# Causal mask of the diagonal exponents on TensorE instead of GpSimd, and attention contractions over 64 rows of each half

## The diff under test

The select on GpSimd is taken out, with its semaphore; what waited for it now waits for the exponential itself. In its place, the scores of a diagonal chunk stay open for accumulation, and two matmuls of 512 columns add the mask (0 or -1e30) to them, with the mask as stationary operand and the identity, repeated four times, as moving operand. The exponential then gives zero above the diagonal. GpSimd's clearing of the inverse in the first two steps waits for the exponential, where it stood behind the select before. The contractions of maxima and scores take rows 0 to 63 of each half in place of 48 and 50: the rows of `kall` from 48 to 63 are all ones now (16 rows loaded for each half in place of 2), and the other operand is zero in the rows that were not used before.

```diff
--- before.py
+++ after.py
@@ -107,7 +107,7 @@
             "ld_ps", "ld_sb", "v_ps", "v_sb", "dT_st",
 
             "k1_ld", "ka_ld0", "ka_ld1", "kb_ld", "q_ld0", "q_ld1", "max_lg", "max_red", "mx_ready", "mT_done", "qm_ready", "es_ready",
-            "e_lg", "exp_done", "av_done", "ed_masked", "ed_st0", "ed_st1", "x_ld0", "x_ld1",
+            "e_lg", "exp_done", "av_done", "ed_st0", "ed_st1", "x_ld0", "x_ld1",
             "r_done", "rT_sb", "rn_ps", "r_evac",
 
             "rdb_ready", "xb_ready", "zb_ready", "pool_link", "rn_ready", "z_ready", "px_done", "acur", "acc_done", "rr_ready",
@@ -153,7 +153,7 @@
         wrow = sb("wrow", [1, 3 * D], at=prep)
         brow = sb("brow", [1, 4, P], at=prep)
         wvp = sb("wvp", [1, 3, 4, D], BF16, at=prep)
-        onesk = sb("onesk", [2, S], BF16, at=prep)
+        onesk = sb("onesk", [HALF - KR, S], BF16, at=prep)
         wp = sb("wp", [P, 4, P], at=prep)
         bcol = sb("bcol", [P, 4], at=prep)
         cT = sb("cT", [P, B], at=prep)
@@ -460,8 +460,8 @@
                 ld(xin[:, b, :, :], x[b].rearrange("(i p) d -> p i d", p=P))
             sp.wait_ge(s["c_ready"], 2)
             for hh in range(2):
-                sp.dma_start(kall[64 * hh + KR:64 * hh + KR + 2, :, :, :].rearrange("p b g n -> p (b g) n"),
-                             onesk[:, :].unsqueeze(1).broadcast_to([2, B * G2, S])).then_inc(s["k1_ld"], 16)
+                sp.dma_start(kall[64 * hh + KR:64 * hh + HALF, :, :, :].rearrange("p b g n -> p (b g) n"),
+                             onesk[:, :].unsqueeze(1).broadcast_to([HALF - KR, B * G2, S])).then_inc(s["k1_ld"], 16)
 
             sp.wait_ge(s["wt_sb"], (24 + NCH) // 4)
             sp.dma_start(dT_d, dT[:, :, :]).then_inc(s["dT_st"], 16)
@@ -501,7 +501,7 @@
                     sp.wait_ge(s["qm_ready"], 2 * s_ + 2)
                     load_qa(s_ + 2)
                 for bb in range(2):
-                    sp.wait_ge(s["ed_masked"], 2 * s_ + bb + 1)
+                    sp.wait_ge(s["exp_done"], chunk(s_, bb, 1) + 1)
                     sp.dma_start(ed_d[edn(s_, bb)], ed[:, edn(s_, bb), :, :, :]).then_inc(s[ed_st[bb]], 16)
                 if s_ >= 2:
 
@@ -534,7 +534,6 @@
             nc.gpsimd.memset(a_all[:, :, :, :, :], 1.0).then_inc(s["c_ready"], 1)
             nc.gpsimd.memset(mx[:, :, :], 0.0).then_inc(s["c_ready"], 1)
             nc.gpsimd.memset(qa[:, :, :, :, :], 0.0).then_inc(s["c_ready"], 1)
-            zero = g.to_reg(0.0)
             n = [0]
 
             def lk(ins):
@@ -543,13 +542,9 @@
             def clear_inverse(ss):
                 if ss >= 2:
                     g.wait_ge(s["z_ready"], ss - 1)
+                else:
+                    wait_alone(g, "exp_done", chunk(ss, 1, 1) + 1, "passed_pool")
                 lk(nc.gpsimd.memset(zb[:, ss % 2, :, :], 0.0))
-
-            def mask(s_, bb):
-                wait_alone(g, "exp_done", chunk(s_, bb, 1) + 1, "passed_pool")
-                block_ed = ed[:, edn(s_, bb), :, :, :]
-                nc.gpsimd.affine_select(out=block_ed, in_=block_ed, compare_op=ALU.is_ge, fill=zero, base=0,
-                                        pattern=[[0, G2], [0, 2], [1, P]], channel_multiplier=-1).then_inc(s["ed_masked"], 1)
 
             def scaled(ss):
                 par = ss % 2
@@ -569,8 +564,6 @@
                 nc.gpsimd.tensor_tensor(to, to, rsb[:, par, :, :, 0:HD], ALU.add).then_inc(s["rn_ready"], 1)
 
             for s_ in range(STEPS):
-                mask(s_, 0)
-                mask(s_, 1)
                 clear_inverse(s_)
                 scaled(s_)
                 right_side(s_)
@@ -858,7 +851,7 @@
                 for m in range(count):
                     for hh in range(2):
                         place = to[:, hh * 512 + m * w:hh * 512 + (m + 1) * w]
-                        last = mm(place, qa[64 * hh:64 * hh + KR, par, bb, g0 + m, :], kall[64 * hh:64 * hh + KR, batch(s_, bb), g0 + m, c0:c0 + w],
+                        last = mm(place, qa[64 * hh:64 * hh + HALF, par, bb, g0 + m, :], kall[64 * hh:64 * hh + HALF, batch(s_, bb), g0 + m, c0:c0 + w],
                                   start=m == 0, stop=not last_block, skip_group_check=True)
                 if last_block:
                     for m in range(count):
@@ -873,9 +866,14 @@
                     pe.wait_ge(s["qm_ready"], 2 * s_ + bb + 1)
                 bank_free(pe, "e", which)
                 to = turn_bank("e", which)
+                diagonal = n < 2
                 for k, g2, hh, j in blocks(i, n):
-                    last = mm(to[:, k * P:(k + 1) * P], kall[64 * hh:64 * hh + KR + 2, batch(s_, bb), g2, j * P:(j + 1) * P],
-                              qm[64 * hh:64 * hh + KR + 2, par, bb, g2, :], start=True, stop=True)
+                    last = mm(to[:, k * P:(k + 1) * P], kall[64 * hh:64 * hh + HALF, batch(s_, bb), g2, j * P:(j + 1) * P],
+                              qm[64 * hh:64 * hh + HALF, par, bb, g2, :], start=k % 4 == 0 or not diagonal, stop=not diagonal, skip_group_check=diagonal)
+                if diagonal:
+                    for hh in range(2):
+                        last = mm(to[:, hh * 512:(hh + 1) * 512], maskb[:, :], identb[:, :].unsqueeze(1).broadcast_to([P, 4, P]),
+                                  start=False, stop=True, skip_group_check=True)
                 last.then_inc(s["e_lg"], 1)
 
             def sums_back(g_):
@@ -893,7 +891,7 @@
                 for s_, bb, n, ends in sums_at[g_]:
                     i = block_of(s_)
                     if n < 2:
-                        pe.wait_ge(s["ed_masked"], 2 * s_ + bb + 1)
+                        pe.wait_ge(s["exp_done"], chunk(s_, bb, 1) + 1)
                     else:
                         pe.wait_ge(s["exp_done"], chunk(s_, bb, n) + 1)
                     if (s_, bb, 0) not in started and (s_ or bb):
```

## The program it belongs to

```python
# 16 heads of 8 dimensions; q and k rotated, scale = 8 ** -0.5
logits = einsum('bhqd,bhkd->bhqk', q, k) * scale
probs = softmax(logits + causal_mask, axis=-1)
L = eye(s) - tril(probs, -1)
rhs = diagonal(probs)[..., None] * v
A = solve_triangular(L, rhs, lower=True)
attn_output = A.transpose(0, 2, 1, 3).reshape(b, s, 128)
return attn_output @ Wd.T + bd
```

## The kernel as it stood

| | before |
|---|---|
| median of 3 runs | 2015.76 us (2006.58 to 2024.3) |
| span of the profiled execution | 2014.4 us |
| TensorE matmul busy | 1527.8 us (76%) |
| VectorE busy | 1590.8 us (79%) |
| ScalarE busy | 571.9 us (28%) |
| GpSimd busy | 152.1 us (8%), of it 67.0 us in the 32 selects |
| chain that ended last | VectorE 46%, TensorE 41% |
| mean granted TensorE clock | 0.718 of full speed |

### Profiler output for the unedited kernel

The page is one execution under the profiler, slowest core; times in us unless marked ns, Lnnn a source line. Parts: engine busy times, 40 slices in busy tenths (PEclk is TensorE's granted clock), DMA queues, the critical chain, the costliest instruction groups (busy, mean ns, idle before and its releaser), DMA issues.

```text
span 2014.4 us, 49860 instructions
## 1 busy us (share of the span) xinstructions
PE 1527.8 (76%) x21856; PEld 1034.5 (51%) x21856; DVE 1590.8 (79%) x3723; ACT 571.9 (28%) x810; POOL 152.1 (8%) x121
## 2 busy tenths in 40 slices
PE   5763576777977777878879787579788887878876
PEld 4442354444645545545545555347466564746556
DVE  5972888888597697788796762688988989898897
ACT  2001122332333342333434353131322313132230
POOL 1001111111111011011010110000000000000000
PEclk9775565665566675666775655679798988989898
DMA  5569322230222032021120223000000000000000
GB/s 153 125 154 173 62 62 62 62 62 31 41 62 54 10 62 54 10 62 47 18 53 3 54 51 89 1 1 2 6 7 1 6 1 6 2 6 7 1 6 7
DMA packets 130497, 84.30 MB, mean 42 GB/s; under 512 B 100710, under 2 KB 118248, under 8 KB 125800
## 3 DMA queue, kind: packets, MB, share of 16 engines
q1 hardware_dynamic: 130280, 81.11, 18.2%
HBM read 31.54 MB, written 49.28 MB: 40 GB/s over the span
## 4 chain that ended last, share of the span: by engine, by line
DVE 46%; PE 41%; issue 5%; ACT 4%; SPq 2%; POOL 1%; DMA 1%; DVEq 0%; POOLq 0%; ACTq 0%
DVE mraw L1251 11%; DVE tb L1292 7%; DVE zb L1297 7%; PE pb L1015 5%; PE pb L930 4%; PE pb L910 4%; PE pb L940 3%; PE pb L1040 3%; PE pb L1029 3%; DVE iv L1359 3%; PE pb L877 3%; PE pb L861 2%; DVE sv L1352 2%; DVE r L1435 2%; DVE su L1446 2%
## 5 line engine op out<-in xcount | busy, mean ns | idle before, releaser
L1251 DVE TENSOR_REDUCE mraw<-pb 128x2 f32<-128x1024 f32 (+3 forms) x304 | 350.6, 1163 | 71.6 <-PE pb L866 52.7
L636 ACT ACTIVATE et<-pb 128x1024 f32<-128x1024 f32 x224 | 229.4, 1024 | 267.1 <-PE pb L877 266.2
L1292 DVE TENSOR_TENSOR tb<-cst,zb 128x31 f32<-128x31 f32 (+15 forms) x496 | 193.2, 389 | 72.3 <-POOL cst L559 59.8
L861 PE MATMUL pb<-kall,qa 48*128 48x512 bf16 (+3 forms) x768 | 162.2, 460 | 91.9 <-DVE mraw L1251 76.0
L1297 DVE TENSOR_TENSOR zb<-zb,tb 128x31 f32<-128x31 f32 (+15 forms) x496 | 193.1, 389 | 13.5
L910 PE MATMUL pb<-et,a_all 128*9 128x128 f32 x3584 | 200.8, 362 | 0.6 <-ACT et L636 0.2
L1029 PE MATMUL pb<-r,hoty 128*128 128x64 bf16 x3072 | 129.6, 211 | 66.5 <-DVE r L1435 55.7
L877 PE MATMUL pb<-qm,kall 50*128 50x128 bf16 x2304 | 156.9, 278 | 22.3 <-ACT ed L636 9.3
L1029 PEld LDWEIGHTS pb<-r,hoty 128*128 128x128 bf16 x3072 | 123.2, 110 | 78.1 <-DVE r L1435 58.0
L1015 PE MATMUL pb<-h2T,down_s 128*128 128x512 f32 x256 | 133.4, 675 | 34.0 <-ACT su L711 34.0
L877 PEld LDWEIGHTS pb<-qm,kall 50*128 50x128 bf16 x2304 | 94.8, 118 | 91.1 <-issue 42.2
(11 more groups left out here) (189 smaller groups left out, 2301.9 us busy)
## 6 DMA issues: line engine op xcount, KB each, us to landing
ed_d<-ed SPq DMA_DIRECT2D x32, 1024.0 KB, 4.5
cst<-ed_d SPq DMA_DIRECT2D x128, 64.0 KB, 5.1
qs_d<-qkp SPq DMA_DIRECT2D x48, 128.0 KB, 2.4
ks_d<-qkp SPq DMA_DIRECT2D x48, 128.0 KB, 2.4
qa<-qs_d SPq DMA_DIRECT2D x64, 96.0 KB, 2.7
kall<-ks_d SPq DMA_DIRECT2D x8, 672.0 KB, 19.8
xin<-L_attn_hidden_states SPq DMA_DIRECT2D x4, 512.0 KB, 8.0
out<-xs SPq DMA_DIRECT2D x8, 256.0 KB, 2.2
```

The source lines that it names most:

```text
L636: nc.scalar.activation(dst, src, ACT.Exp, scale=SCALE).then_inc(s["exp_done"], 1)
L861: last = mm(place, qa[64 * hh:64 * hh + KR, par, bb, g0 + m, :], kall[64 * hh:64 * hh + KR, batch(s_, bb), g0 + m, c0:c0 + w], start=m == ...
L1251: V.reduce_max(mraw[:, bb, :, g0:g0 + count, c0 // 512], unit_bank(k)[:, :].rearrange("p (e n) -> p e n", e=2)[:, :, 0:count * w].rearrang ...
L1292: V.tensor_tensor(tb[:, 0:u, 0:w], xb[:, par, j:j + 1, u:].broadcast_to([P, u, w]), zb[:, par, 0:u, j:j + 1].broadcast_to([P, u, w]), ALU. ...
```

## Forecast, written ahead of the run

It took VectorE and TensorE in turn to set the attention's end: maxima, triangular inverse and the matmuls feeding them. 2016 - 41 - 10 + 22 + 2 - 15 = 1974 us, range 1920 to 2025.

## Timing with the edit

Faster: a run takes 2.5% less time than it did.

The changed kernel takes 1967.12 us (median of 4 runs, 1963.27 to 1977.01) against 2015.26 us before: a ratio of 0.9753, 95% interval 0.9709 to 0.9797. A second series, on another occasion, gave 0.9754 (0.9726 to 0.9782). The prediction was 1974 us.

A forecast was written before the change was run, and what follows sets the result against it.

The forecast's parts named there:

- mechanism named as the largest term: Attention: small VectorE operations stretched beside GpSimd's select, 24 on the chain at about 1.7 us each; removing them saves 41 us.
- 15 us, uncertainly, to a denser TensorE: Attention: a denser TensorE with fewer idle rows may be granted the high clock more often, shortening its matmuls; 15 us saved.
- the step by which about half of the mask matmuls' time reaches the end: Attention: with TensorE busy 74 to 89%, about half of the added mask matmuls' time should reach the end; 22 us lost.
- the estimated 32 to 58 us: TensorE, before the exponential: engine time of 128 added mask matmuls, 0.5 to 0.9 us for each of 64 chunks.
- the 2 us for the larger load of ones: Load of ones: the larger load falls mostly where the queue has room; 2 us lost.
- the 10 us for blocks that reach the inverse earlier: Attention: blocks go to memory and the inverse up to two selects (4 us) sooner, shortening the path where awaited; 10 us saved.
- the wider contraction adds no time at a given clock: Contractions of maxima and scores: widening adds rows, not columns, so no time.

## Looking back

### Why the prediction was right

The forecast was 1974 us, the measured time 1967 us. The mechanism named as the largest term was right; several smaller terms were mis-sized and happened to balance. That the sum came within 7 us is in part luck.

- The main cause of the measured 2.5% is that VectorE is no longer held beside GpSimd's select. The prediction read from the timeline that a small product took 2.07 us instead of 0.36 while a select ran, counted 24 such pieces on the chain of waits, and put 41 us on them. That price was about right. Measured: VectorE's busy time in the attention fell from 805.8 to 757.5 us at the same number of instructions. With selects that nobody waits for put back on a spare tile, the ratio to the kernel before went from 0.9754 back to 0.9928, some 35 us, for 36 us of VectorE's time. With the mask moved to TensorE alone, contractions and ones as before, the ratio was 0.9831, 34 us below the kernel before.
- The second cause is the granted clock, and its term was too small. The prediction gave 15 us, uncertainly, to a denser TensorE. The runs show its premises: the clock of the attention was 0.71 with 64 rows and 0.66 with 48 and 50, and 0.68 with 64 rows but without the mask matmuls. From 0.66 to 0.71 TensorE's busy time in the attention fell from 822.3 to 780.1 us, by 5.1%; from 0.62 to 0.66, with the select kept, from 808.4 to 775.0 us, by 4.1%. Both fit some 10% for a tenth of full speed. With everything else of the change in place, contractions of 48 and 50 rows took 1993.16 us and those of 64 rows 1968.72 us: 24 us, with the clock of the attention at 0.66 and 0.71. The same widening with GpSimd's select kept gave a ratio of 1.000, although the clock rose there from 0.62 to 0.66 and TensorE was busy 33 us less: it waited 32.5 us longer for VectorE. It brought there no more than the some 10 us that the load of ones costs. That the clock pays more once VectorE's stalls are gone fits both comparisons, but a run that separates the load there was not made.
- Wrong was the step by which about half of the mask matmuls' time reaches the end, 22 us. They hold 51 us of TensorE, inside the estimated 32 to 58 us. The estimate took the two matmuls of a mask pair to go one behind the other, and the trace shows it: the second started 0.41 us after the first at the low clock and 0.23 at the high one, so that a pair took 1.03 and 0.60 us, where the two in different halves of the earlier trace rows started together and took 0.61 and 0.39 us. But leaving the mask matmuls out gave a ratio to the kernel before of 0.9776 (0.9735 to 0.9816) against 0.9754 (0.9726 to 0.9782) with them: nothing that can be measured, and at most some 6 us. Without them the clock of the attention was 0.68 instead of 0.71, and TensorE waited 23 us longer for VectorE's work on the maxima.
- Wrong was the 2 us for the larger load of ones, on the ground that the queue had room. It lengthened the store of the down table from 5.20 to 11.30 us, behind which VectorE's work on queries and keys starts, and the first scaled blocks came at 207.4 us instead of 198.4. In all six profiled executions with the large load these blocks came at 204.2 to 211.4 us, in the two with the small one at 198.4 and 198.6. The two kernels with the mask on TensorE and narrow contractions, one with 16 rows of ones and one with two, have ratios of 0.9879 and 0.9831, some 10 us apart; their intervals overlap, so the size rests on the traces.
- Wrong were the 10 us for blocks that reach the inverse earlier, of which the traces show nothing: VectorE waited for the scaled blocks 59.8 us before and 59.2 us after. GpSimd scales the blocks with reciprocals that VectorE computes. In all 16 steps it waited for these first, and for the loaded blocks in one step alone, 26.9 us before and 26.1 after: in the other 15 steps, blocks that come earlier start nothing earlier.

The parts by ratios of 2016 us, one step upon the other: 34 us gained by the swap of the mask, 10 us lost by the load, 25 us gained by the rows. They add up to the whole because each starts where the one before it ended, and another order gives other parts: with the select kept, rows and load together brought nothing (ratio 1.000), and the swap upon them brought 50 us, with 49 us less of VectorE's time. So the swap is the largest part in either order, at 34 to 50 us, and the rows' part hangs on it.

The trace shows for how long the product is held: with two inputs in SBUF, it ended 0.2 us after the select (2.07 us in place of 0.36, beside a select of 2.18 us). That the wider contraction adds no time at a given clock is shown too: a pair of 512-column matmuls took 0.61 us at the low clock and 0.39 at the high one with 48 rows in the kernel before and with 64 in the changed one, and eight score matmuls took 0.61 and 0.40 us in both kernels, with 50 and 64 rows. Through the granted clock the rows did matter here, by 24 us once the mask was on TensorE.

### What to carry to other kernels

An engine that nobody waits for can still set the time, as the selects on a spare tile did here by some 35 us: look in the timeline for small VectorE operations that take several times their usual length, and see what GpSimd does in the same microseconds. Work moved to TensorE can be free where TensorE waits for VectorE anyway, as the mask was here (ratio 0.9754 with its matmuls, 0.9776 without). A higher TensorE clock may be worth more after the engine it waits for has been relieved: the same rows brought 24 us after that, and nothing together with their load before it. So measure parts of a change in more than one order. A bulk fill is not free if a transfer that starts the next stage is queued behind it: the store behind the larger load of ones took 11.30 us in place of 5.20.

### What the runs showed of the hardware

Rows of the contraction that multiply ones by zeros raised the granted clock of the attention from 0.66 to 0.71 with the mask on TensorE, and, together with their load, from 0.62 to 0.66 with it on GpSimd; in the stretches of single mask pairs shown above the granted clock was 0.50 or 1.00, and these are means over the stage. The number of matmuls and their columns was the same. Why the rows raise it is open.

Not every VectorE operation beside a select is held. In the kernel before, beside 30 of the 32 selects, one operation with its inputs in SBUF alone was stretched until about the end of the select, together by some 50 us, about the 48.3 us by which VectorE is busy less after the change; beside the other two VectorE did only reductions from PSUM, of usual length. A reduction from PSUM ran 1.22 us beside a select as it does elsewhere, and the small operation behind it, with one input in SBUF, took 0.91 us instead of 0.20 and ended within 0.1 us of the select; two reductions from PSUM beside the next select took 2.31 us together, which is no longer than usual. Whether it is the source that counts was not tested by itself:

```profile
497.02 1.22 DVE L1251 TENSOR_REDUCE mraw<-pb 128x2 f32<-128x1024 f32 x1
497.09 2.02 POOL L551 TENSOR_SCALAR_AFFINE_SELECT ed<-ed 128x2048 f32<-128x2048 f32 x1 [37.97 <-ACT ed L636]
498.27 0.91 DVE L1264 TENSOR_SCALAR mx<-mraw 128x16 bf16<-128x16 f32 x1
...
504.69 2.31 DVE L1251 TENSOR_REDUCE mraw<-pb 128x2 f32<-128x1024 f32 x2
505.06 2.02 POOL L551 TENSOR_SCALAR_AFFINE_SELECT ed<-ed 128x2048 f32<-128x2048 f32 x1 [5.95 <-ACT ed L636]
```
